# Last attention layer: scores of two units per step in four banks, value product and its turned form in one bank, one projection bank

**Profiler page.** How to read it: one execution, slowest core, us unless ns; L and a number is a source line. 1 busy time by engine, 2 the same in 40 slices (tenths; PEclk the granted TensorE clock), 3 DMA queues, 4 the chain that set the end, 5 groups by cost and what they waited for, 6 DMA issues and landing times. The chain is left out here.

```text
span 2005.1 us, 36071 instructions
## 1 busy us (share of the span) xinstructions
PE 1895.3 (95%) x13584; PEld 1530.8 (76%) x13584; DVE 1116.0 (56%) x1961; ACT 1155.8 (58%) x2489; POOL 806.2 (40%) x654
## 2 busy tenths in 40 slices
PE   7999988997989999999999999999999979999997
PEld 5666656776878888888888888888888868755554
DVE  6999997887543333334334333333333365378786
ACT  5888875554226665656565656656565553255452
POOL 1000013554125544545444444444454331255664
PEclk9999999999999999999999999999999999899998
DMA  3010002002023212122232222221210110100000
GB/s 98 26 48 25 25 12 98 24 1 86 1 95 114 83 55 95 54 75 74 75 106 74 74 94 76 74 74 53 95 61 35 43 44 1 35 27 22 17 11 22
DMA packets 34810, 110.36 MB, mean 55 GB/s; under 512 B 3536, under 2 KB 12752, under 8 KB 30032
## 3 DMA queue, kind: packets, MB, share of 16 engines
q1 hardware_dynamic: 34640, 108.05, 15.7%
HBM read 101.75 MB, written 6.29 MB: 54 GB/s over the span
## 5 line engine op out<-in xcount | busy, mean ns | idle before, releaser
L1841 ACT ACTIVATE l_probs<-l_psS,l_peak 128x129 f32<-128x129 f32 x512 | 181.4, 367 | 180.2 <-DVE l_peak L1904 179.6
L1056 POOL TENSOR_TENSOR l_s_sb<-l_s_sb,l_peak 128x1024 f32<-128x1024 f32 x96 | 182.8, 1904 | 156.0 <-DVE l_peak L1158 155.7
L1789 POOL TENSOR_TENSOR l_probs<-l_probs,l_rden 128x512 f32<-128x512 f32 x128 | 133.7, 1044 | 223.0 <-DVE l_rden L1907 222.6
L1934 DVE TENSOR_TENSOR l_v<-l_psW,l_vb 128x512 f32<-128x512 f32 x128 | 88.3, 690 | 174.7 <-PE l_psW L41 174.6
L1774 POOL TENSOR_TENSOR l_w_odd<-stage,l_w_odd 128x1024 fp32r<-128x1024 f32 x48 | 114.3, 2381 | 149.3 <-ACT l_w_odd L1817 149.3
L1900 DVE SCALAR_TENSOR_TENSOR l_attT<-l_psA,l_cols,l_attT 128x512 fp32r<-128x512 f32 x128 | 96.0, 750 | 134.0 <-ACT l_attT L1827 134.0
L1860 ACT ACTIVATE l_probsT<-l_psT 128x512 f32<-128x512 f32 x128 | 79.0, 617 | 155.3 <-PE l_psT L2026 155.3
L392 DVE TENSOR_REDUCE l_peak<-l_psS 128x4 f32<-128x1024 f32 x128 | 156.2, 1220 | 15.4 <-PE l_psS L501 14.3
L2057 PEld LDWEIGHTS l_psA<-l_probsT,l_v 128*128 128x128 f32 x1024 | 126.4, 191 | 38.5 <-ACT l_probsT L1860 35.7
L1150 DVE SCALAR_TENSOR_TENSOR l_s_sb<-l_psS,l_mask 128x1024 f32<-128x1024 f32 x96 | 117.2, 1221 | 69.2 <-PE l_psS L1232 68.5
L2057 PE MATMUL l_psA<-l_probsT,l_v 128*128 128x128 f32 x1024 | 143.8, 283 | 9.9 <-ACT l_probsT L1860 9.4
(11 more groups left out here) (190 smaller groups left out, 4725.3 us busy)
## 6 DMA issues: line engine op xcount, KB each, us to landing
stage<-in_l_qkv SPq DMA_DIRECT2D x32, 1536.0 KB, 6.2
l_cT<-ctxT SPq DMA_DIRECT2D x16, 1024.0 KB, 6.4
l_raw_o<-in_l_o SPq DMA_DIRECT2D x32, 512.0 KB, 3.6
ctxT<-l_cT SPq DMA_DIRECT2D x16, 256.0 KB, 2.0
stage<-in_m_w SPq DMA_DIRECT2D x4, 1024.0 KB, 8.7
l_c_raw<-in_ctx SPq DMA_DIRECT2D x16, 128.0 KB, 2.4
l_vb<-in_l_vrows SPq DMA_DIRECT2D x8, 256.0 KB, 5.1
X<-in_x SPq DMA_DIRECT2D x1, 1792.0 KB, 9.6
```

The source lines that it names most:

```text
L1056: pool.tensor_tensor(s_sb[:, s % RING], s_sb[:, s % RING], peak[:, s % RING].rearrange("p (n a) -> p n a", a=1) .to_broadcast([P, UNIT, P] ...
L1789: pool.tensor_tensor(p, p, rden[:, s % 2].rearrange("p (b a) -> p b a", a=1) .to_broadcast([P, GROUP, P]), ALU.mult).then_inc(normed, 1)
L1841: ins = act.activation(probs[:, s % 2, b], psS[:, b, 0:KEYS], ACT.Exp, bias=peak[:, s % 2, b:b + 1], accum_out=den[:, s % 2, b:b + 1])
```

**Timings so far.**

- median of 3 runs: 2011.07 us (1999.03 to 2011.36)
- the profiled execution's own time: 2006.87 us
- its span: 2005.1 us
- TensorE (PE) busy: 1895.3 us, 95%
- VectorE (DVE) busy: 1116.0 us, 56%
- ScalarE (ACT) busy: 1155.8 us, 58%
- GpSimd (POOL) busy: 806.2 us, 40%
- TensorE waits for VectorE before scores, from 1740 us on: 6.2 us, 5 times

**Task.**

```python
q = q.reshape(b, l, KVH, GROUPS, HD).transpose(0, 2, 3, 1, 4)
k = k.reshape(b, s, KVH, HD).transpose(0, 2, 1, 3)
v = v.reshape(b, s, KVH, HD).transpose(0, 2, 1, 3)
scores = jnp.einsum('bkgld,bksd->bkgls', q, k) * scale
scores = scores + encoder_attention_mask[:, :, None, :, :]
attn = jax.nn.softmax(scores, axis=-1)
out = jnp.einsum('bkgls,bksd->bkgld', attn, v)
...
out = out @ Wo + bo
x = out + hidden_state
...
return (x - mu) * jax.lax.rsqrt(var + EPS) * gamma + beta
```

**Change tried.** For the last layer alone, `psS` becomes two pairs of banks, and at every even step TensorE issues the scores of units s and s+1 together, on all four groups of 32 rows. To make room, `psO` and `psN` become one bank, taken from the two that the projections had; the projections and turnings keep one. A value product now waits for `normed` of the one before instead of `o_out`. Layer 1 keeps its banks and its order.

```diff
         def bank(kind, n, G):
-            return psW[place[kind, n, G] % 2]
+            return psW[place[kind, n, G] % len(psW)]
...
-        psS = t.banks("psS")
         psT = t.banks("psT")
-        psO, psN = t.bank("psO"), t.bank("psN")
         if first:
+            psS = [t.banks("psS")]
+            psO, psN = t.bank("psO"), t.bank("psN")
             psW += [t.bank(f"psW{i}") for i in range(2)]
+        else:
+            psS = [t.banks(f"psS{i}") for i in range(2)]
+            psO = psN = psW.pop()
...
-                if 0 <= s < UNITS:
+                if 0 <= s < UNITS and s % len(psS) == 0:
...
-                        for i in range(2):
-                            slot = slice((2 * half + i) * 32, (2 * half + i + 1) * 32)
-                            out = psS[:, i].rearrange("p (a e k) -> p a e k", a=WIDE, e=EACH)
-                            ins = pe.matmul(out[:, :, e], q_t[slot, tile, at], k_t[slot, tile, b + e],
-                                            start=True, stop=True)
-                    ins.then_inc(scored, 1)
+                        for more in range(len(psS)):
+                            for i in range(2):
+                                part = 2 * (half + more) + i
+                                slot = slice(part * 32, (part + 1) * 32)
+                                out = psS[more][:, i].rearrange("p (a e k) -> p a e k", a=WIDE, e=EACH)
+                                ins = pe.matmul(out[:, :, e], q_t[slot, tile, at], k_t[slot, tile, b + e],
+                                                start=True, stop=True)
+                            if e == EACH - 1:
+                                ins.then_inc(scored, 1)
...
                     if n >= 1:
-                        pe.wait_ge(o_out, n)
+                        pe.wait_ge(o_out if first else normed, n)
...
-                    if pos >= 2:
-                        if uses[pos - 2][0] == "next":
-                            following.freed(pe, uses[pos - 2][1])
+                    before = pos - len(psW)
+                    if before >= 0:
+                        if uses[before][0] == "next":
+                            following.freed(pe, uses[before][1])
                         else:
-                            bank_free(pe, *uses[pos - 2])
+                            bank_free(pe, *uses[before])
```

More of the change, by code:

```diff
@@ L967, in freed @@
             bank_free(pe, what[0], int(what[1]), 0)
-        following = yield Opening(sp_opens, act_opens, dve_opens, pool_opens, pe_opens, freed), psW
+        following = yield Opening(sp_opens, act_opens, dve_opens, pool_opens, pe_opens, freed), tuple(psW)
         following = following[0] if following else None
@@ L1149, in _ @@
                         dve.wait_ge(turned, s - RING + 1)
-                    dve.scalar_tensor_tensor(s_sb[:, s % RING].rearrange("p (h e) k -> p h (e k)", e=EACH), psS[:, :, :].rearrange("p i (a n) -> p (i a) n", a=WIDE), SCALE,
+                    dve.scalar_tensor_tensor(s_sb[:, s % RING].rearrange("p (h e) k -> p h (e k)", e=EACH), psS[s % len(psS)][:, :, :].rearrange("p i (a n) -> p (i a) n", a=WIDE), SCALE,
                                              mask[:, G % 2, b * P:(b + EACH) * P].rearrange("p (a n) -> p a n", a=1)
```

**After the run.** New time over old: 0.9964, so close to no change.

| | before | after |
|---|---|---|
| median | 2007.92 us (20 executions) | 2000.76 us (20 executions) |
| lowest to highest | 1997.78 to 2011.36 us | 1998.12 to 2006.13 us |
| span of the profiled execution | 2005.1 us | 1997.2 us |
| VectorE waits for scores, from 1700 us on | 49.7 us, 43 times | 35.4 us, 25 times |

The ratio after to before is 0.9964 (95% interval 0.9952 to 0.9976), so the change makes the kernel about 7 us faster.

What follows compares the result with a forecast made beforehand. TensorE was taken to set the pace, VectorE second. The 36 us of saved score slots come back as waits for normalisation, with 6 to 13 us lost beyond that: net about +6 us, so 2017 us, range 1996 to 2036.

Steps and rivals of the forecast that it cites:

- Four row groups at once: Last layer's scores on TensorE: two units share one slot, saving 1.13 us per pair, 32 pairs, 36 us of work.
- The loop through the shared bank: Value product waits for VectorE's normalisation of the one before; scores through turning run in series, about 6.5 us a pair.
- The forecast's figure for such a pair before: A last-layer pair without projections before the change: two score slots, two turnings, value product, half-size turning, 5.9 to 6.0 us.
- What projections and evictions add to the loop: Odd-step projections and their VectorE evictions add 1.2 to 1.4 us a pair, giving 7.7 to 7.9 against 7.5 before.
- the forecast loss: Over the last layer's 32 pairs, 0.2 to 0.4 us lost on each, 6 to 13 us in all.
- the first and last groups, with fewer projections, lose less: Last layer's first and last groups: smaller loss than the others because they hold fewer projections; no size given.
- The single projection bank "adds little": One last-layer bank for projections and turnings: little added, most waits falling together with the loop's; no figure.
- The other side as the forecast put it: Evictions and the layer norm's VectorE work absorbed in slack: a pair takes 6.9 us, the kernel ends near 1990 us.

**Why the prediction missed by its sign.**

The forecast was +6 us, 2017 us; measured were 2000.76 us against 2007.92 us, a ratio of 0.9964. The time lay in the range, which was 40 us wide, and the direction was wrong.

**The main cause of the outcome.** Pairing the scores is worth somewhat more than the bank moves that make room for it cost. By the kernels' times pairing brings about 20 us and the moves cost about 13: with both bank moves and no pairing the kernel took 1.0063 of the time before (2021.74 us), with pairing 0.9964. Pairing takes 32 x 1.13 = 36 us of work from TensorE; with it, waits for the normalisation before a value product rose from 5.4 to 21.4 us and those for the exponentials before a turning from 0.7 to 5.6 us, so 21 us of the 36 turned into waiting. Where TensorE kept its full clock the two sides nearly balance: pairing takes 3.9 us off a group of 16 units, the bank moves add 2.65 us to it, and they add about 4 us once at the end of the layer. That is an estimate of some 15.5 against 15 us for the layer. Accordingly the executions with the highest mean clock show only 1 to 2 us of gain, and most of the 7 us in the medians appears only where the clock dipped.

**Four row groups at once: right.** Two units' scores took 1.14 us, one unit's had taken 1.13 us.

**The loop through the shared bank: right.** The forecast gave 6.5 us for scores, mask, maximum, normalisation, value product and turning in series. The trace has 6.35 us. With the shared bank alone, a pair without projections rose from 5.68 to 6.36 us; with the normalisation put ahead of the maximum, it fell to 5.62 us. The forecast's figure for such a pair before, 5.9 to 6.0 us, was summed too high: five and a half slots at its own 1.03 us give 5.7, and 5.68 was measured.

**What projections and evictions add to the loop: the step that failed.** The forecast added 1.2 to 1.4 us a pair, for 7.7 to 7.9 us a pair after, and took 7.5 us a pair before, from a period of 60 us for eight pairs that its windows of 20 us do not show. Measured at full clock in both, eight pairs took 60.69 us before and 59.48 us after, so 7.59 and 7.44 us a pair: after was overestimated by 0.3 to 0.5 us and before underestimated by 0.1 us. Both errors point the same way, and over 32 pairs they are 11 to 18 us, enough to take away the forecast loss. The forecast put one average addition on the loop of every pair. But the pairs differ: in the two of a group that hold the value projection or both output projections, TensorE's own work is the limit, and there pairing gave 1.06 and 1.05 us of its 1.13 us against the same banks without pairing; in pairs where the loop or VectorE is the limit it gave nothing. That the first and last groups, with fewer projections, lose less had the right order: they gained 5.57 and 3.50 us, though part of that is the clock.

**The single projection bank "adds little": too small.** The forecast gave it no figure. On top of the shared bank it adds 1.1 us a group at full clock, and alone it adds 1.9 us. At the end of the layer the last turnings and output projections run one after the other with their evictions: from the last mask to the end of the layer norm it took 26.95 us in place of 21.54. Of these 5.41 us about 2.6 are this queue, 1.56 arose before the first turning, and 1.25 are a projection at half clock that takes 1.68 us at full. With the second turning and the second projection put in a score bank the end took 24.25 us. With the single bank alone the kernel took 1.0078 of the time before, part of it at a lower clock (0.979 against 0.983 in the mean).

**The clock: not in the forecast at all.** In the profiled execution before, TensorE fell to half clock in three of the layer's four groups. In the first, score slots took 2.08 in place of 1.13 us, and two of them, a turning and a key projection together lost 4.0 us (0.95 + 0.95 + 0.88 + 1.20), most of the first group's 5.57 us of gain between the two traces. A second profile of the changed kernel did fall there, for 6.8 us, and its first group took 53.03 us, so this part of the gain varies between executions. Over 22 and 12 executions on one chip the best ones differ by 1.1 us (1997.89 and 1996.80), the medians by 8.8. Over all executions on record at a mean clock of 0.988 (four and five) the change is worth 1.1 us, at 0.983 (seven and three) 9.3 us. Why a dip costs the changed kernel less is not shown. That a slow stretch disappears in TensorE's waits fits the profile but was not tested alone, and the slope of time against clock does not prove it: it was 2.1 us per 0.001 before and 1.2 with the change on one chip, but 1.2 before as well on another.

**The other side as the forecast put it** (evictions absorbed in slack, 1990 us) went in the right direction, but to a third of its way.

What stays open: how the 7 us divide between a clock that falls less often and a kernel that minds it less. The runs have both effects and no kernel that separates them.

**What to carry to other kernels.**

Work taken from the engine that sets the pace is worth only what is left after the loops between engines: look at each step of the schedule, not at the mean, for here the same saving gave 1.06 us in one pair and nothing in the next. When a buffer is given up to make room, price it alone, and look at the end of the stage, where nothing else fills the waits. And before a difference of a few us is put down to a schedule, compare the two kernels' executions at the same granted clock.

**What the runs showed of the hardware.**

- TensorE's falls to half clock in the middle of the layer, between 1755 and 1950 us. In four traces with scores one unit at a time they came to 3.4 us (before), 13.6 us (shared bank alone), 30.7 us (one projection bank alone) and 3.4 us (both). In four traces with paired scores (the change twice, and two variants) there was none, though TensorE was less busy.
- Seven of these nine falls began 0.1 to 1.3 us behind the end of a value projection (24 records, 2.85 us at full clock). In the groups after the first, 7 of 12 value projections had a fall behind them with scores one unit at a time, and 0 of 12 with paired scores. With the shared bank alone, in TensorE's timeline:

```profile
1803.69 2.85 PE L41 MATMUL l_psW<-l_w,l_cT 128*128 128x64 f32 x24
1806.46 1.94 PE L1233 MATMUL l_psS<-stage,l_q_t 32*128 32x512 f32 x4
```

  TensorE was busy for 7.85 of the 8 us from 1800 to 1808 us (windows of 4 us: 3.85 and 4.00), with the fall at the end of them. The score slots there used two of the four row groups. So a busy TensorE did not keep its clock there, while the changed kernel, busy for 51 us in 60, kept it in the same part of the layer. Which property of the work decides was not isolated.
- Other falls came behind waits of TensorE. The two that were left of the nine (one projection bank alone) came behind idle times of 1.3 and 1.5 us, and the fall of 10.2 us in the fourth group before behind one of 1.9 us. Paired scores were not free of them either: near the end of the fourth group, just behind the stretch counted above, three of the four traces fell for 3.4 us, behind waits of 2.2, 2.2 and 3.0 us. In the changed kernel:

```profile
1950.17 1.06 PE L1258 MATMUL l_psW<-l_probs,l_v 128*32 128x512 f32 x8 [2.21 <-DVE l_att L1141]
1951.17 1.86 PE L1268 MATMUL l_psT<-ident,l_s_sb 128*128 128x128 f32 x8
```

- The Trainium skill, "TensorE: Matmul & The Clock Gate", section "What's actually happening", has two states of this clock, 1.2 and 2.4 GHz, set by how busy TensorE has been. The two levels agree with the windows here (0.50 and 1.00); "busy" as the profile counts it does not order these kernels: the falls behind the value projections came in the busier ones.
